# Row statistics of seven norms computed in the layer ahead, with earlier weight loads and activation tables set ahead of loops

**Trace summary.** The page is one execution under the profiler, slowest core; times in us unless marked ns, Lnnn a source line. Parts: engine busy times, 40 slices in busy tenths (PEclk is TensorE's granted clock), DMA queues, the critical chain, the costliest instruction groups (busy, mean ns, idle before and its releaser), DMA issues.

```text
span 2581.1 us, 64062 instructions
## 1 busy us (share of the span) xinstructions
PE 2032.8 (79%) x19949; PEld 1145.3 (44%) x20012; DVE 1828.4 (71%) x3668; ACT 1323.7 (51%) x2738; POOL 558.6 (22%) x1128
## 2 busy tenths in 40 slices
PE   4449884678888778549999995549999999999745
PEld 3336552467777543223444443323333333333434
DVE  5855657655655556748888874559999999999471
ACT  3311114543333220225777774428888888888512
POOL 3322233034444300201111111001112111111303
PEclk9755557989999979878999997669999999999877
DMA  2342210000000000031111110041111111111001
GB/s 58 78 120 68 68 45 18 6 3 0 0 0 0 1 9 0 11 110 30 33 31 33 35 25 4 4 113 39 40 40 38 37 38 40 39 37 34 22 0 33
DMA packets 140880, 86.61 MB, mean 34 GB/s; under 512 B 67338, under 2 KB 120211, under 8 KB 140756
## 3 DMA queue, kind: packets, MB, share of 16 engines
q1 hardware_dynamic: 140756, 84.95, 12.9%
HBM read 57.01 MB, written 27.26 MB: 33 GB/s over the span
## 4 chain that ended last, share of the span: by engine, by line
PE 56%; DVE 24%; issue 7%; ACT 6%; DMA 2%; SPq 2%; POOL 2%; DVEq 0%; POOLq 0%; ACTq 0%; another core or an unknown queue 0%; PEldq 0%
PE psum L2132 13%; PE psum L2110 11%; PE psum L2121 7%; DVE ba_blockmax L2371 5%; DVE X L1296 3%; PE psum L2141 2%; PE psum L659 2%; DVE dn_arena L939 1%; ACT tt_sg L1649 1%; DVE tt_aT L1704 1%; PE psum L648 1%; PE psum L682 1%; PE psum L1620 1%; PE psum L1611 1%; PE psum L411 1%
## 5 line engine op out<-in xcount | busy, mean ns | idle before, releaser
L2371 DVE TENSOR_REDUCE ba_blockmax<-psum 128x16 f32<-128x1024 f32 x512 | 602.3, 1218 | 34.3 <-PE psum L2110 31.7
L2214 ACT ACTIVATE ba_pt<-psum 128x512 f32<-128x512 f32 x1024 | 551.0, 599 | 71.0 <-PE psum L2121 53.0
L2110 PE MATMUL psum<-ba_ks,ba_qs 64*128 64x512 bf16 x1024 | 341.9, 414 | 41.3 <-DMA ba_ks<-ba_kstk 21.1
L2373 DVE TENSOR_REDUCE sa_negmax<-psum 128x1 f32<-128x1024 f32 x256 | 304.3, 1221 | 85.8 <-PE psum L2110 77.9
L2214 ACT ACTIVATE sa_pt<-psum 128x512 f32<-128x512 f32 x512 | 269.8, 599 | 116.4 <-remote 58.9
L2132 PE MATMUL psum<-ba_pt,ba_vh 128*32 128x256 f32 x4096 | 314.5, 390 | 0.1
L2121 PE MATMUL psum<-ba_qs,ba_ks 64*128 64x512 bf16 x1024 | 313.3, 381 | 0.8 <-ACT ba_pt L2214 0.8
L2110 PE MATMUL psum<-sa_ks,sa_qs 96*128 96x512 bf16 x512 | 207.1, 410 | 31.7 <-DMA sa_ks<-sa_kstk 24.7
L2110 PEld LDWEIGHTS psum<-ba_ks,ba_qs 64*128 64x128 bf16 x1024 | 113.0, 149 | 233.2 <-issue 230.5
L2121 PE MATMUL psum<-sa_qs,sa_ks 128*128 128x512 bf16 x449 | 170.4, 383 | 1.8 <-ACT sa_pt L2214 1.6
L2132 PEld LDWEIGHTS psum<-ba_pt,ba_vh 128*32 128x32 f32 x4096 | 92.3, 108 | 154.7 <-issue 146.7
(11 more groups left out here) (476 smaller groups left out, 3889.3 us busy)
## 6 DMA issues: line engine op xcount, KB each, us to landing
ba_qs<-ba_qstk SPq DMA_DIRECT2D x128, 48.0 KB
ba_ks<-ba_kstk SPq DMA_DIRECT2D x128, 48.0 KB
dn_pst<-dn_arena SPq DMA_DIRECT2D x32, 128.0 KB, 2.4
dn_tst<-dn_arena SPq DMA_DIRECT2D x8, 512.0 KB, 5.8
dn_arena<-dn_tst SPq DMA_DIRECT2D x8, 512.0 KB, 4.4
dn_arena<-dn_pst SPq DMA_DIRECT2D x8, 512.0 KB, 5.9
ba_qs<-ba_qstk SPq DMA_DIRECT2D x128, 32.0 KB
ba_ks<-ba_kstk SPq DMA_DIRECT2D x128, 32.0 KB
```

Source lines behind the costliest of these rows:

```text
L2110: last = nc.tensor.matmul(bank(2 * slot + h), qs[b][0:KP, :].rearrange("p (a r) -> p r a", r=NTB)[:, r, :], ks[b][0:KP, h * HALF:(h + 1) * ...
L2214: nc.scalar.activation(pt[x_][:, :, h * P:(h + 1) * P].rearrange("p j (a m) -> p j a m", m=2), bank(4 + slot).rearrange("p (a j m) -> p j ...
L2371: ins = nc.vector.tensor_reduce(blockmax[g][:, r, :], src.rearrange("p (n s) -> p n s", s=BLOCK), AXX, ALU.max, negate=True)
L2373: ins = nc.vector.tensor_reduce(negmax[g][:, r:r + 1], src, AXX, ALU.max, negate=True)
```

**Timings so far.**

- time, median of 3 runs: 2584.36 us (2582.66 to 2586.03)
- profiled execution, its time / its span: 2582.86 us / 2581.1 us
- PE busy: 2032.8 us (79%)
- DVE busy: 1828.4 us (71%)
- ACT busy: 1323.7 us (51%)
- POOL busy: 558.6 us (22%)
- mean granted clock of TensorE: 0.862
- chain that ended last: PE 56%, DVE 24%, issue 7%, ACT 6%, DMA 2%, SPq 2%, POOL 2%

**Task.**

```python
def _layernorm(x, axis=-1, eps=1e-05):
    m = jnp.mean(x, axis=axis, keepdims=True)
    v = jnp.var(x, axis=axis, keepdims=True)
    return (x - m) / jnp.sqrt(v + eps)
...
x = x + layer(_layernorm(x))
```

**Patch.** Each of the first seven layers makes an object `Early` for the norm behind it. It splits the 32 tiles into pieces; once a piece has its last addition, VectorE takes its statistics inside that layer, and GpSimd its roots. The next norm begins with the normalisation. Weight loads (`first_loads`) go ahead of `turn_over`. The fills of the attentions move between the projections; channel mix, test-time MLP and routed feed-forward make one Sigmoid on one element ahead of their loops; several loops are written out. The delta net's first reloads of T and P go ahead of its last stores.

```diff
+class Early:
...
+    def stats(self, v, tiles):
+        for n in tiles:
+            self.k.nc.vector.bn_stats(self.k.stats[:, n, :], self.k.X[:, n, :]).then_inc(self.own, 1)
+            self.n += 1
+    def aggregate(self, v, tiles):
+        v.wait_ge(self.own, self.n)
+        for n in tiles:
+            self.k.nc.vector.bn_aggr(self.k.mv[:, n, :], self.k.stats[:, n, :]).then_inc(self.own, 1)
+            self.n += 1
+    def spread(self, v, j):
+        v.wait_ge(self.own, self.n)
+        self.k.nc.vector.tensor_scalar(self.place(self.k.var, j), self.place(self.k.mv[:, :, 1], j), EPS, None,
+                                       ALU.add).then_inc(self.k.varied, 1)
+    def whole(self, v, j):
+        self.stats(v, self.tiles(j))
+        self.aggregate(v, self.tiles(j))
+        self.spread(v, j)
+    def roots(self, p, j):
+        p.wait_ge(self.k.varied, self.first + j + 1)
+        self.k.nc.gpsimd.tensor_tensor(self.place(self.k.rstd, j), self.place(self.k.var, j), self.k.mhalf[:, 0:self.pieces[j][2]],
+                                       ALU.pow).then_inc(self.k.rooted, 1)
...
 def layer_norm(...):
     def vector(v):
         k.start(v, layer)
+        if not early:
             for at in halves:
...
         for g in range(NG):
             if g % (NG // 2) == 0:
+                if early:
+                    v.wait_ge(k.rooted, early.rooted_for(range(halves[h].start, halves[h].stop)))
...
 def sine_ffn(k):
+    early = Early(k, "sf", [(g * GROUP, 1, GROUP) for g in range(NG)])
             for f in range(NF):
+                if f == 3 and n >= 2:
+                    v.wait_ge(added[g], i + 1)
+                    early.whole(v, n - 2)
                 v.wait_ge(y_in[f], n + 1)
...
 def delta_net(k):
+    early = Early(k, "dn", [(m, M, B) for m in range(M)])
         for m in range(M):
+            if m == M - 2:
+                load(0)
+                load(1)
...
+                if c >= 3 * Q + 3 and c % Q == 3 and c < NCH - 1:
+                    m = c // Q - 3
+                    if y == 0:
+                        v.wait_ge(x_in, m + 1)
+                    early.stats(v, early.tiles(m)[y * B // 2:(y + 1) * B // 2])
...
+        for m in range(M - 4, M):
+            v.wait_ge(x_in, m + 1)
+            early.whole(v, m)
...
 def channel_mix(k):
+    early = Early(k, "cm", [(b * 2 * GROUP, 1, 2 * GROUP) for b in range(B)])
-        with v.Fori(0, B) as i:
+        for i in range(B):
             for g in range(2):
                 mix(i, g)
+            if i:
+                early.whole(v, i - 1)
             for g in range(2):
                 add(i, g)
             c.restart()
         nc.vector.tensor_copy(part[0][:, 0:1], part[0][:, 0:1]).then_inc(k.layer_done, 1)
+        early.whole(v, B - 1)
...
     def scalar(a):
-        with a.Fori(0, B) as i:
+        c.step(nc.scalar.activation(relu[0:1, 0:1], k.mhalf[0:1, 0:1], ACT.Sigmoid))
+        c.restart()
+        for i in range(B):
             for g in range(2):
                 a.wait_ge(rk[g], i + 2)
+                a.wait_ge(added[g], i + 1)
+                c.do(nc.scalar.activation(gate[g][:, :], k.psum[:, 2 + g, :], ACT.Sigmoid))
                 a.wait_ge(kv[g], i + 1)
                 c.do(nc.scalar.activation(relu[:, :], k.psum[:, 4 + g, :], ACT.Relu))
-                a.wait_ge(added[g], i + 1)
-                c.do(nc.scalar.activation(gate[g][:, :], k.psum[:, 2 + g, :], ACT.Sigmoid))
...
 def dense_experts(k):
+    early = Early(k, "de", [(g * GROUP, 1, GROUP) for g in range(NG)])
         def add_experts(n, i, g, more=True):
             for pair in range(GROUP // 2):
                 for h in range(HALVES):
+                    if n and pair == 0 and h == 0:
+                        early.whole(v, n - 1)
                     v.wait_ge(expert[h], n * (GROUP // 2) + pair + 1)
-                    k.plain(v)
...
-        groups(v, add_experts)
+        for n in range(NG):
+            add_experts(n, n // 2, n % 2, more=n < NG - 1)
         nc.vector.tensor_copy(m[:, 0:1], m[:, 0:1]).then_inc(k.layer_done, 1)
+        early.whole(v, NG - 1)
...
 def attention(k, tag, H, HD, blocked):
+        early = Early(k, tag, [(0, 1, N // 2), (N // 2, 1, N // 2 - 2), (N - 2, 1, 2)])
     def scalar(a):
-        with a.Fori(0, B) as i:
+        for i in range(B):
...
+                if 2 * i + g < 4:
+                    clear(a, 2 * i + g)
...
         def body(n, c):
             for x_ in range(NTB):
+                if not blocked and c == N - 1 and x_ == 0:
+                    v.wait_ge(added, N - 1)
+                    early.whole(v, 0)
+                    early.whole(v, 1)
...
 def build(nc, dram, out):
+            k.programs["sync"].insert(at + (0 if n else 3), k.opening)
```

More of the change, by code:

```diff
@@ L83, in __init__ @@
         self.free = []
+        self.stats = self.sb("row_stats", [P, NT, 6])
+        self.mv = self.sb("row_mv", [P, NT, 2])
+        self.var = self.sb("row_var", [P, NT])
+        self.rstd = self.sb("row_rstd", [P, NT])
+        self.varied = self.sem("varied")
+        self.rooted = self.sem("rooted")
+        self.pieces = 0
+        self.opening = None
+        self.early = None
     def sb(self, name, shape, dt=F32, ctx=None):
@@ L101, in add, with first_loads @@
             self.programs[e].append(f)
+    def first_loads(self, f):
+        self.opening = f
     def plain(self, eng):
@@ L112, in start, with __init__, place, tiles @@
             eng.wait_ge(self.consts_in, 64)
-def layer_norm(k, tag, twice=False, affine=None, affine_in=None, place=None, first_scalar=None, second_vector=None):
+class Early:
+    def __init__(self, k, tag, pieces):
+        self.k, self.pieces, self.first = k, pieces, k.pieces
+        self.own, self.n = k.sem(f"{tag}_early_own"), 0
+        k.pieces += len(pieces)
+        k.early = self
+    def place(self, x, j):
+        first, step, count = self.pieces[j]
+        return x[:, first:first + step * (count - 1) + 1:step]
+    def tiles(self, j):
+        first, step, count = self.pieces[j]
+        return [first + step * n for n in range(count)]
+    def stats(self, v, tiles):
[19 more added lines that the diff above has]
+                                       ALU.pow).then_inc(self.k.rooted, 1)
+    def rooted_for(self, tiles):
+        return self.first + 1 + max(j for j in range(len(self.pieces)) if set(self.tiles(j)) & set(tiles))
+def layer_norm(k, tag, twice=False, affine=None, affine_in=None, place=None, second_vector=None):
     nc = k.nc
     tag = f"{tag}_norm"
+    early, k.early = k.early, None
     ready = [k.sem(f"{tag}_ready{g}") for g in range(2)]
@@ L126, in layer_norm @@
     written = [k.free_sem(f"{tag}_xt{g}") for g in range(2)]
-    var_in, root_out = k.sem(f"{tag}_var"), k.sem(f"{tag}_root")
-    own = k.sem(f"{tag}_ln_own")
     ctx = k.layer_ctx
     xn = [k.sb(f"{tag}_xn{g}", [P, GROUP, D], ctx=ctx) for g in range(2)]
[L131 to L135, removed]
+    stats, mv, rstd = k.stats, k.mv, k.rstd
+    if twice or not early:
+        var_in, root_out = k.sem(f"{tag}_var"), k.sem(f"{tag}_root")
+        own = k.sem(f"{tag}_ln_own")
+        root = k.sb(f"{tag}_root_buf", [P, NT], ctx=ctx)
+        tmp = k.sb(f"{tag}_ln_tmp", [P, 2, NT], ctx=ctx)
     shift = k.sb(f"{tag}_shift", [P, NT], ctx=ctx)
@@ L142, in vector @@
         k.start(v, layer)
[L143 to L153, removed]
+        c = Chain(v, own) if twice or not early else None
+        if not early:
+            for at in halves:
+                for n in range(at.start, at.stop):
+                    c.do(nc.vector.bn_stats(stats[:, n, :], k.X[:, n, :]))
+                c.sync()
+                for n in range(at.start, at.stop):
+                    c.do(nc.vector.bn_aggr(mv[:, n, :], stats[:, n, :]))
+                c.sync()
+                nc.vector.tensor_scalar(tmp[:, 0, at], mv[:, at, 1], EPS, None, ALU.add).then_inc(var_in, 1)
+            if second_vector is not None:
+                second_vector(v)
         if twice:
             for h, at in enumerate(halves):
-                v.wait_ge(root_out, h + 1)
+                if early:
+                    v.wait_ge(k.rooted, early.rooted_for(range(at.start, at.stop)))
+                else:
+                    v.wait_ge(root_out, h + 1)
                 c.step(nc.vector.tensor_tensor(tmp[:, 0, at], rstd[:, at], rstd[:, at], ALU.mult))
@@ L159, in vector @@
                 nc.vector.tensor_scalar(tmp[:, 0, at], tmp[:, 1, at], EPS, None, ALU.add).then_inc(var_in, 1)
+            if early and second_vector is not None:
+                second_vector(v)
         for g in range(NG):
@@ L163, in vector @@
                 h = 2 * g // NG
-                v.wait_ge(root_out, (3 if twice else 1) + h)
+                if early:
+                    v.wait_ge(k.rooted, early.rooted_for(range(halves[h].start, halves[h].stop)))
+                if twice or not early:
+                    v.wait_ge(root_out, (1 if early or not twice else 3) + h)
```

(102 more changed lines are left out.)

37 lines of the change are left out of this document (20 added, 17 removed).

**Estimate beforehand.** It took the layer boundaries, where VectorE alone reads 32 row tiles while TensorE and ScalarE wait, as the main cost to remove. Savings of 47 + 10 + 2 less 16.5 us made 42 us: 2542 us, range 2524 to 2564.

**Outcome.** New time over old: 0.9779, so faster.

The kernel after takes 2527.9 us (median of 4 runs, 2527.64 to 2528.37) beside 2585.2 us for the kernel before in the same comparison: a ratio of 0.9779, 95% interval 0.9762 to 0.9796, or 57 us less. The profiled executions differ by 54.9 us of span.

The account below looks back on a forecast made before the run.

Parts of the forecast that it names:

- Seven gaps would fall from 71 to 24 us, by 47: At the layer boundaries, VectorE's statistics leave the gaps; 71 us become some 24 us, which removes 47 us.
- Channel mix gains about 10 us from its tables: In channel mix, ScalarE's two 1.28 us table loads per round, set ahead without the loop, save about 10 us.
- Tables elsewhere load while ScalarE waits: Outside channel mix, table loads fall where ScalarE waits anyway; no saving was counted for them.
- Earlier reloads in the delta net give 2 us: In the delta net, issuing loads earlier saves 2 us.
- The dense experts lose 6.5 us: VectorE paces the dense experts: seven pieces of 1.5 us enter, the unrolled loop returns about 4 us; 6.5 us lost.
- The product tails: The product tails and the attention's last head should absorb the statistics moved into them; no loss was counted.
- The delta net loses 3 us, the sine layer 4, the buffer fills moved into the attentions' projections 3: Work given back: sine layer may lose 4 us, delta net 3, fills moved into both attention projections 3.
- The strongest way to a slower kernel: In-order VectorE puts about 64 us of statistics on earlier layers' path, some 45 stalls of 0.6 us: about 2590 us; slower 0.03.

**Why the prediction was right, and where its terms were off.**

The forecast was 2542 us in a range of 2524 to 2564; the time is 2527.9 us. The direction and the main cause hold. **Main cause:** VectorE no longer makes 32 tiles of statistics between two layers while the other engines wait. The seven gaps, each from a layer's last addition to x to the next norm's first normalised tile, shrank by 50.6 us, and with the statistics alone put back the kernel took 2554.44 us, 26.5 us more. The difference between the two numbers is what the layers that now hold the statistics pay: in the trace of that kernel four of their bodies are 24.6 us shorter, the dense experts' by 12.6, the blocked attention's by 7.0, the sine layer's by 2.8 and channel mix's by 2.2.

- *Seven gaps would fall from 71 to 24 us, by 47.* Measured 50.6. The mechanism and the size are right. What the forecast did not see is that 18.5 us of the gain hang on the weights' coming sooner. It had no term for the loads. With the loads again behind the turn-over of the semaphores, which waits until every engine has left the layer, the kernel took 2546.41 us, 18.5 us more: self-attention's first normalised tile waits for them (4.6 us), and the first products of other layers too, the routed layer's most (6.6 us). Before, 9 us of statistics hid that lateness: in the kernel with the statistics put back, where the loads stay early, self-attention's gap (16.1 us) and the routed layer's time are as long as before the change. The two parts of the change need each other, so their shares do not add up.
- *Channel mix gains about 10 us from its tables.* Right: with its ScalarE program alone put back the kernel took 2537.12 us, 9.2 us more, for eight loads of 1.28 us. Its body shrank by 12.3 us; the other 3 us were not taken apart. The back end places table loads per block, says the Trainium skill ("ScalarE activation tables: per-element evaluation and per-set limits", Table sets in the compiler and the runtime); the trace agrees: the loop body, entered again in every round, held two loads a round, and the rounds written out hold none. Whether writing them out was needed is open: in the test-time MLP, whose loop stays, one Sigmoid ahead of it took 15 loads down to 1.
- *Tables elsewhere load while ScalarE waits.* Borne out: the change also took 14 loads of 1.28 us out of the test-time MLP and 10 out of the routed layer, whose times went from 414.5 to 412.0 us and from 144.0 to 144.0.
- *Earlier reloads in the delta net give 2 us.* This is the term that was sized worst. With these reloads of T and P behind the layer's last stores again the kernel took 2538.53 us, 10.6 us more. The reloads were issued at 134.8 us of the span and not at 168.0, so the recurrence, the layer's long serial stretch, started at 162.3 and not at 172.7, and since it takes 197 us either way, all of it reached the end. The forecast named nothing that starts the recurrence: before, its first product came 4.7 us behind the issue of these reloads. Of the 33 us by which they moved, 10.4 counted; then VectorE's own preparation starts it.
- *The dense experts lose 6.5 us.* Measured 7.5 in the stretch of the additions, made of larger parts than forecast: 12.7 us for the statistics against 10.5, and 5.2 us back, put down to the loop, against 4. The layer's other 1.7 us lie ahead of its first addition, where kernels with the same code took 34.1 to 36.4 us; they do not come from the statistics.
- *The product tails, where a layer's output projections are added to x, and the attention's last head absorb theirs.* Right for the test-time MLP (its tail took 21.6 us before, 21.4 after) and for self-attention (480.9 us both times), wrong for the blocked attention. There the additions came every 0.9 to 1.8 us, after waits of 0.2 to 1.1 us, and a piece of 1.45 us does not fit into one: the tail grew by 7.0 us and its gap shrank by 7.6. With the statistics of this tail and of the dense experts put back the kernel took 2523.37 us, so these two moves gain nothing between them, and the dense one loses: its stretch to the next norm is 6.1 us shorter without it.
- *The delta net loses 3 us, the sine layer 4, the buffer fills moved into the attentions' projections 3.* The recurrence did not lengthen at all; the sine layer's body grew by 2.6 us. The blocked attention grew by 2 us outside its tail, where the fills went; they were not tried alone. The test-time MLP's body shrank by 2.5 us, which was not forecast; among the runs its body took 411.2 to 415.9 us, so that is not clear of chance.
- *The strongest way to a slower kernel*, all the statistics on the path of the layers ahead with stalls behind it, happened in two layers of seven only. Its price, 2590 us, holds only the 64 us of statistics; the 45 stalls of 0.6 us that it names would make about 2616.

So the forecast came out 15 us too cautious: 8.6 us from the reloads, 3.6 from the gaps, 3 from a delta net that lost nothing, and smaller terms, against 7 us lost in the product tail. That it came within 15 us is in part luck: terms that were too small and one that was missed stood against each other.

**What to carry to other kernels.**

In this kernel, work moved from a gap into the tail of the layer ahead was free where its engine waited longer in each step than one piece takes (1.57 us against 1.45 in the test-time MLP), and cost its time where it waited less (at most 1.1 us in the blocked attention). Compare the piece with the idle time in brackets, step by step, and not with the engine's busy share. When a gap closes, ask what arrives next: here it was the weights, and moving their loads was worth as much as a third of the whole gain. Look at what releases the first step of a long serial stretch, since every microsecond by which the stretch starts sooner can reach the end, as 10.4 us did here.

**What the runs showed of the hardware.**

- The granted clock of TensorE in the dense experts' additions was 1.00 (the level of 2.4 GHz) before. After, its mean was 0.91: about 17 of the 98.5 us, in five spells, ran at 0.50, the level of 1.2 GHz. With those statistics put back it was 1.00 again. What made it fall is not shown: TensorE was idle for 19.3 us of that stretch after, but for 19.1 before, at 1.00, and for 15.9 with the statistics put back. VectorE waited 10.5 us for the products after and 7.6 with the statistics put back, so about 3 us of the 12.7 went into longer waits for products, and the clock can have had its part only there.
- In the kernel with the loads behind the turn-over, TensorE stood idle for 5.2 us ahead of the routed layer's first products, and their first 3.3 us ran at 0.50; in the kernel after the same products ran at 1.00.
- A table load cost its 1.28 us and no more: with channel mix's ScalarE program put back, the next activation in the first round starts 0.01 us behind the load (1551.47 + 1.28, then 1552.76), and eight loads put back cost 9.2 us. The Trainium skill ("ScalarE: Activation LUTs", What ACT_TABLE_LOAD costs) adds a drain of about 1.38 us to every switch. Here no such time shows, not even at the round's second load, which starts 0.02 us behind an activation (1552.76 + 0.60, then 1553.38), and the measurement decides.
- GpSimd's root of 4 tiles takes 1.01 us and of 16 tiles 2.9 us in the kernel after.
